# A fused attention and LoRA block on eight cores: third group's statistics ahead of the own residual, two PSUM banks exchanged, one GpSimd addition moved back

### What does this kernel compute?

```python
sa, ca, ga, sb, cb, gb = split(silu(c) @ wmod, 6)         # per sequence, 256 each
ga, gb = (2 * (g >= 0) - 1) * maximum(abs(g), 0.25)       # for each of the two gates
h = layernorm(x) * (1 + ca) + sa
q, k, v = split(h @ W_qkv + b_qkv)                        # 16 heads of 16
# token i attends to itself and to i - 1, i - 2, i - 4, ... i - 1024: 12 distances
a = softmax(where(mask, q @ k.T * 16 ** -0.5, -inf)) @ v
x = x + ga * (a @ W_proj + b_proj)
h = layernorm(x) * (1 + cb) + sb
base = h @ base_W.T + base_b
shared = (h @ shared_A.T) @ shared_B.T
w = top-2 of softmax(h @ router_W.T + router_b), renormalised
routed = sum over e of w[e] * (h @ routed_A[e].T) @ routed_B[e].T    # 6 experts, rank 16
out = x + gb * (base + shared + routed)
```

### Which lines change?

The banks of group 0's values are exchanged: its first half goes to `pA[1]`, its second to `pA[0]`, with TensorE's waits for the matching copy. On GpSimd the residual bias of the second half is added behind that half's products instead of ahead of them. On ScalarE the first whole-tile activation of group 1 comes ahead of the second copy of the queries. On VectorE the SiLU column comes ahead of the statistics of the second two slots, the statistics of group 1 (`stats_slots(2)`, the third load) ahead of the own tokens' first residual, and the high part of group 1 ahead of the normalisation of group 0.

```diff
--- before.py
+++ after.py
@@ -190,7 +190,7 @@
         pL = [pS[0], pA[1], pA[0]]
         pR = [pS[0], pA[1]]
         KEY_BANKS = pA[2:4]
-        VALUE_BANKS = {OWNG: [pS[1], pS[1]], 1: pA[0:2], 0: pA[0:2]}
+        VALUE_BANKS = {OWNG: [pS[1], pS[1]], 1: pA[0:2], 0: pA[1::-1]}
 
         pK = pS
 
@@ -457,10 +457,10 @@
             presum(0)
             pv_products(0, PV_P[3:])
             scale(wproj_sb[:, :, :], HALVES, 0)
-            residual_bias(1)
             pv_products(1, PV_P[:3])
             presum(1)
             pv_products(1, PV_P[3:])
+            residual_bias(1)
             scale(wbase_sb[:, :, :], HALVES, 1)
             g_.tensor_tensor(wup_sb[:, :], wup_sb[:, :], gates[0:NG + 1, 1, :], ALU.mult).then_inc(scaled_done, 1)
             second_norm(0)
@@ -580,8 +580,8 @@
             normalise_own(2)
             queries_copy(0)
             hT_part(1)
+            hT_whole(1, 0)
             queries_copy(1)
-            hT_whole(1, 0)
             hT_whole(1, 1)
             values_out(2, 0)
             queries_biased()
@@ -842,19 +842,19 @@
             v.memset(warm_sb[:, :], 0.0).then_inc(warm_set, 1)
             stats_slots(0)
             negated_means(0)
+            silu_column()
             stats_slots(1)
-            silu_column()
             normalise_slots(1)
             shift_scale()
             hT_last(OWNG)
-            hT_rest(OWNG, 0)
             stats_slots(2)
             negated_means(2)
+            hT_rest(OWNG, 0)
             hT_rest(OWNG, 1)
             stats_slots(3)
             own_keys_out()
+            hT_last(1)
             normalise_slots(3)
-            hT_last(1)
             modulation_sums(silu_row, 0, 2)
             hT_rest(1, 0)
             hT_rest(1, 1)
@@ -1014,7 +1014,7 @@
                 elif g == 1:
                     pe.wait_ge(lo_done, len(GROUPS) * HALVES)
                 if g == 0:
-                    pe.wait_ge(val_read, VALS.index((g + 1, n)) + 1)
+                    pe.wait_ge(val_read, VALS.index((g + 1, 1 - n)) + 1)
                 pe.wait_ge(wlo_done, len(SPLIT))
                 wait_part(lo_done, g, HALVES - 1)
                 for t in range(first, last):
```

### What does the profiler show before the change?

The page is one execution under the profiler, slowest core; times in us unless marked ns, Lnnn a source line. Parts: engine busy times, 40 slices in busy tenths (PEclk is TensorE's granted clock), DMA queues, the critical chain, the costliest instruction groups (busy, mean ns, idle before and its releaser), DMA issues.

```text
span 69.8 us, 1354 instructions; the slowest of 8 cores (68.6 to 69.8 us)
## 1 busy us (share of the span) xinstructions
PE 63.1 (90%) x450; PEld 48.6 (70%) x450; DVE 55.1 (79%) x161; ACT 29.6 (42%) x57; POOL 43.5 (62%) x62
## 2 busy tenths in 40 slices
PE   2999997999599999999999969999999999899910
PEld 1333694786598896464956769999899967598700
DVE  1085415999799999999969999999999678889440
ACT  0714139827899996332182153031301442632200
POOL 6319033769629999999549969999999605200000
PEclk9999999999999999999999999999999999999996
DMA  0968999999851455587667500000000000000051
GB/s 0 243 157 249 284 303 271 282 309 317 257 122 33 137 157 163 170 271 203 187 191 208 148 1 0 0 0 0 9 0 0 0 0 5 0 0 5 34 208 59
DMA packets 6861, 8.69 MB, mean 125 GB/s; under 512 B 1467, under 2 KB 4420, under 8 KB 6854
## 3 DMA queue, kind: packets, MB, share of 16 engines
q1 hardware_dynamic: 6566, 8.61, 41.6%
q10 hardware_dynamic: 288, 0.00, 0.2%
HBM read 4.93 MB, written 0.52 MB: 78 GB/s over the span
## 4 chain that ended last, share of the span: by engine, by line
PE 58%; POOL 15%; DVE 7%; ACT 6%; issue 6%; POOLq 1%; ACTq 0%
POOL prod L404 13%; PE pQ L1079 10%; PE pS L905 10%; PE pA L1025 9%; PE pS L1052 5%; PE pA L1091 4%; PE pA L1079 3%; DVE bn L630 3%; ACT xhat L484 3%; PE pQ L1122 2%; PE pS L917 2%; PE pQ L1135 2%; PE pA L1100 1%; POOL rstd L359 1%; PE pS L1060 1%
## 5 line engine op out<-in xcount | busy, mean ns | idle before, releaser
L421 POOL TENSOR_TENSOR prod<-probs,vals 128x512 f32<-128x512 f32 x8 | 8.4, 1057 | 0.7 <-ACT vals L535 0.6
L710 DVE TENSOR_TENSOR prod<-pQ,keys_own 128x512 f32<-128x512 f32 x14 | 8.6, 679 | 0.0
L905 PE MATMUL pS<-warm_sb 128*128 128x512 bf16 x18 | 6.9, 570 | 1.2 <-DVE warm_sb L842 1.2
L1079 PE MATMUL pQ<-circ_sb,prod 128*128 128x128 f32 x66 | 8.0, 272 | 0.0
L1079 PEld LDWEIGHTS pQ<-circ_sb,prod 128*128 128x128 f32 x66 | 7.4, 140 | 0.1
L404 POOL TENSOR_TENSOR prod<-queriesT,keys_back 128x512 f32<-128x512 f32 (+1 forms) x6 | 7.0, 1193 | 0.0
L404 POOL TENSOR_TENSOR prod<-queriesT,keys_own 128x512 f32<-128x512 f32 (+1 forms) x5 | 5.8, 1181 | 1.9 <-ACT queriesT L477 1.9
L395 POOL TENSOR_TENSOR wqkv_lo<-wqkv_sb,wqkv_hi 128x512 fp32r<-128x512 f32 x3 | 3.9, 1287 | 4.3 <-ACT wqkv_hi L507 4.3
L630 DVE BATCH_NORM_STATS2 bn<-xs 128x6 f32<-128x256 f32 x12 | 4.3, 413 | 2.5 <-DMA xs<-in_x 2.5
L905 PEld LDWEIGHTS pS<-warm_sb 128*128 128x128 bf16 x18 | 2.4, 138 | 5.3 <-issue 3.8
L1052 PE MATMUL pS<-prod,sel_sb 128*32 128x256 f32 x96 | 5.8, 382 | 0.1
(11 more groups left out here) (154 smaller groups left out, 165.3 us busy)
## 6 DMA issues: line engine op xcount, KB each, us to landing
xs<-in_x SPq DMA_DIRECT2D x2, 512.0 KB, 9.0
wmodT_sb<-in_wmodT SPq DMA_DIRECT2D x1, 1024.0 KB, 12.6
xhat<-vals SPq DMA_DIRECT2D x4, 224.0 KB, 3.1
wqkv_sb<-in_wqkv SPq DMA_DIRECT2D x3, 256.0 KB, 6.9
wqkv_sb<-vals SPq DMA_DIRECT2D x3, 224.0 KB, 3.0
xs<-in_x SPq DMA_DIRECT2D x2, 256.0 KB, 3.2
wmod_sb<-in_wmod SPq DMA_DIRECT2D x2, 256.0 KB, 5.7
wmod_sb<-vals SPq DMA_DIRECT2D x2, 224.0 KB, 4.0
```

The source lines that it names most:

```text
L421: g_.tensor_tensor(prod[h][k][:, :].rearrange("p (a d) -> p a d", d=DH), probs[h][:, k, :].unsqueeze(2).broadcast_to([P, PH, DH]), values_ ...
L710: v.tensor_tensor(prod[h][k][:, :].rearrange("p (a t) -> p a t", a=HALVES), pQ[:, :, h * PW:(h + 1) * PW], keys, ALU.mult).then_inc(qkv_do ...
L905: t_.matmul(pS[1][:, :], warm_sb[:, 0:P], warm_sb[:, :], start=True, stop=True)
L1079: ins = t_.matmul(pW[i][:, (m * n + t) * P:(m * n + t + 1) * P], prod[h][k][:, at:at + P], ident, start=(k == PV_ORDER[h][0] and t == 0 an ...
```

### What were the times without the change?

| | |
|---|---|
| time, median of 3 runs | 71.33 us (71.11 to 71.66) |
| profiled execution, its own time | 71.53 us |
| its span, slowest core (core 3) | 69.8 us (all cores 68.6 to 69.8) |
| busy: PE / DVE / ACT / POOL | 63.1 / 55.1 / 29.6 / 43.5 us |
| share of the chain that ended last | PE 58%, POOL 15%, DVE 7%, ACT 6%, issue 6% |
| of it POOL prod L404 | 13% |
| mean granted TensorE clock | 0.991 on core 3, 0.999 or more elsewhere |

### Did it help?

Change in run time: +1.4%.

The changed kernel takes 72.45 us (median; 71.94 to 72.54) against 71.35 us before (71.11 to 71.66). The ratio is 1.0137 with a 95% interval of 1.0075 to 1.0199: slower by 0.98 us, between 0.5 and 1.4 us. The profiled execution itself took 71.94 us, 0.41 us more than that of before. Times are medians of all executions, but the ratios leave out those that were longer because some cores ran at a lower granted clock. A ratio is taken against the kernel before executed beside the tested one; beside the first four experiments that kernel had a median of 71.68 us.

What follows compares the result with a forecast made beforehand. ScalarE's second queries copy, through GpSimd's products, was taken to set the end. With 0.1 to 0.7 us lost in front and 0 to 0.1 us gained behind, about +0.45 us on 71.33 us gave 71.8 us, range 71.0 to 72.2.

Steps and rivals of the forecast that it cites:

- the chain: ScalarE's second queries copy starts GpSimd's products, which run to about 32 us; TensorE's scores wait for the first half's last.
- the sum (0.45 us): Whole kernel: 0.1 to 0.7 us later in front, 0 to 0.1 us earlier behind; about +0.45 us for the slowest core.
- That the copy sets the end: First stretch: GpSimd's products start when ScalarE's second queries copy ends; a 0.71 us activation now stands ahead of it.
- How much the earlier statistics give back: First stretch: third group's statistics ahead of the residual gain at most 0.61 us, nothing where tokens come late.
- The lower end: First stretch: the queries copy ends 0.1 us later at best, as GpSimd was idle only 0.61 us before the statistics.
- That the exchanged banks bring nothing: Second stretch: TensorE's 0.69 us wait at 40.7 us goes but is lost again before the tail; 0.1 us may stay.
- The strongest way to the other side: GpSimd does not bind at 55 us, most of 0.69 us stays, slow cores' tokens early: 70.8 us; no separate chance given.

Runs made afterwards that it cites:

- the first four experiments: ScalarE's swap alone on the kernel before, 72.36 us; on the changed kernel, put back: ScalarE's order and VectorE's normalisation 71.62, normalisation alone 72.29, ScalarE's order alone 76.06 us.

### Why the prediction missed: the copy in front and a port that was left out

Forecast were 71.8 us (71.0 to 72.2); 72.45 us were measured. The direction and the chain were right; the sum (0.45 us) was too small by half.

**Main cause.** The change puts a whole-tile activation of ScalarE ahead of its second copy of the queries, and GpSimd's query-key products, which wait for that copy, set the end of the kernel. It is the cause of 0.67 of the 0.98 us. With this swap alone on the kernel before, the time was 72.36 us, a ratio of 1.0096 (1.0053 to 1.0139), or 0.69 us more than the 71.68 us of the kernel before executed beside it. GpSimd's first product came 8.55 us behind the third group's statistics instead of 7.88 us, 0.67 us later, with everything behind it unchanged (48.93 against 48.95 us).

**That the copy sets the end** held, as did the reading that GpSimd works through to about 32 us (its last product of the first half ends at 31.97 us in the trace before). With ScalarE's order and VectorE's order of normalisation and high part put back, and the other parts of the change kept, the kernel took 71.62 us, a ratio of 0.9991 (0.996 to 1.0023).

**How much the earlier statistics give back** was mis-sized; this is the first step that failed. The prediction said 0.1 us later at best and 0.7 us later where tokens come late, and took 0.45 us, a value between, for the slowest core, which it took to be core 3. The slowest of eight cores decides, and it is apt to be one with late tokens. In the trace of the changed kernel VectorE waited 0.46 to 1.82 us for those tokens on seven of eight cores: the residual that used to run ahead of the statistics had only filled the time until the load landed. Core 3, the one without a wait, started them 1.29 us sooner (11.39 against 12.68 us), and cores 5 and 6 were the slowest of that execution. With the swap alone the kernel took 72.36 us; with the swap, the earlier statistics and the rest of the change except the new place of VectorE's normalisation it took 72.29 us, no difference beyond the intervals (ratios 1.0096 and 1.0077), though the middle core's span fell from 70.1 to 69.8 us over all executions. The term should have been close to the full 0.67 us.

The lower end was no bound either: on core 0, whose tokens were early, the products started 0.59 us sooner than in the trace before (19.86 against 20.45 us). The prediction allowed GpSimd only its 0.61 us of idleness, but the weight subtraction ahead of it also began 0.81 us sooner there (11.74 against 12.55 us); whether by an earlier load was not tested. That core does not decide the time.

**A contention was left out**; this is the second step that failed. The change also moves VectorE's normalisation of group 0 behind the high part of group 1, so that it ran from 19.98 to 21.36 us on the slowest core, into GpSimd's first product at 20.97 us. That product took 1.53 us instead of 1.29 us, and the first four together 5.26 to 5.29 us instead of 5.04 to 5.06 us, on every core. With the normalisation alone put back, the four took 5.04 us again, the way from the first product to the transposes of the second norm fell from 35.83 to 35.59 us, and the kernel took 72.29 us. The prediction does not name this reordering and so put it at nothing. The Trainium skill, SBUF — State Buffer, section "Who interferes with whom", says that VectorE and GpSimd share one pair of SBUF ports as an exclusive lock, held for a whole instruction by whichever issued first, and that `tensor_scalar` in a two-port mode takes it. The traces agree: the loser's duration grows (1.53 against 1.29 us), and no wait is shown.

0.67 and 0.23 us make 0.90 us, of which the rest of the change gives 0.07 us back ahead of the transposes (35.59 against 35.66 us before); measured were 0.98 us, with an interval of 0.5 to 1.4 us. That the profiled execution rose by only 0.41 us fits: its latest statistics started at 12.48 us, those of before at 12.84 us.

**That the exchanged banks bring nothing** was right. TensorE's wait of 0.69 us vanished and came back as 0.83 us of idleness ahead of the transposes of the normalised tokens, since GpSimd's list delivered the reciprocal deviation no sooner. On the whole way from the first product to these transposes, the exchange with the moved addition changed nothing: 35.65 us on six of eight cores against 35.66 us before, in the kernel with ScalarE's order and the normalisation put back. With GpSimd computing the deviation ahead of a scaling of 0.9 us, on the kernel before, the exchange paid: this way took 35.20 us on four cores at full granted clock, and 35.55 us with the earlier deviation but without the exchange and the moved addition.

**The strongest way to the other side** was that GpSimd does not bind at 55 us and that the tokens are early on the slow cores. Neither came about: in the changed kernel TensorE stood idle for 0.83 to 0.85 us on all eight cores for VectorE's normalised tokens, for which VectorE had waited 0.62 us for GpSimd, and the slowest cores were ones where VectorE waited for tokens.

**What the swap was good for** the prediction did not see either. With ScalarE's order alone put back into the changed kernel, GpSimd started 0.66 us sooner behind the statistics and the time rose to 76.06 us (ratio 1.0617): GpSimd's products now interleaved with VectorE's four normalising instructions, which took 4.31 instead of 1.38 us.

### What carries over to other kernels?

Work put ahead of a producer that the end hangs on costs nearly its full duration (here 0.67 us for an activation of 0.74 us), and what is won upstream of it counts only on the core that finishes last; ask what the removed work was hiding (here a load), and take the slowest core's case, not the middle. When a VectorE instruction is moved, look at which GpSimd instruction it will now meet: here VectorE's `tensor_scalar` from SBUF to SBUF and GpSimd's `tensor_tensor` shut each other out, and the series of short instructions took three times as long against the longer ones (4.31 against 1.38 us). A wait removed from TensorE pays only together with the engine that joins it later: here the exchange of banks, with the moved addition, was worth nothing alone, and 0.35 us once GpSimd's reciprocal deviation came earlier.

### What did the runs show of the hardware?

- Four VectorE `tensor_scalar` of 128x256 f32, 1.38 us together when alone, took 4.31 us when GpSimd's products of 1.28 us each came in at the first of them (0.40 us for the first, up to 1.43 us for the others); GpSimd lost 0.08 us on four products (5.12 against 5.04 us). When GpSimd came in at the last of the four, it lost 0.23 us and they nothing (1.38 us). So the cost depends on where in the series GpSimd comes in, by more than a factor of ten (2.9 against 0.23 us). The lost time is inside the instructions' durations; neither idle time nor a releaser tells of it. The Trainium skill, VectorE: DVE Perf Modes, section "Mode 2×_2P — use both read ports for one tensor", names SBUF-to-SBUF f32 `tensor_scalar` as an operation that uses both ports. That fits these rows; the PSUM-sourced high part (`hT_hi`, 0.81 us) kept its time beside GpSimd's products in the same traces.
- Such a delay grows on its way: 2.9 us lost on VectorE became 4.3 us behind the first product (53.3 against 48.95 us), and TensorE's granted clock was 0.53 in the stretch behind its idleness. How much of the 1.4 us between is the clock's was not measured.
